# The process-weight product of a fused transformer block in two halves of its columns, each in a PSUM bank of its own

### Which function is being tuned?

```python
input_acts = gelu(jnp.einsum('bsd,nd->bsn', x, input_patterns))
input_acts_seq = input_acts.mean(axis=1)
top_input_acts, top_input_idx = jax.lax.top_k(input_acts_seq, k_input)      # 256 of 2048
input_repr = jnp.zeros((B, n_input), x.dtype).at[brow, top_input_idx].set(top_input_acts)
process_acts = gelu(jnp.einsum('bn,pn->bp', input_repr, process_input_weights))   # 1024 outputs
top_process_acts, top_process_idx = jax.lax.top_k(process_acts, k_process)  # 128 of 1024
process_weights = jax.nn.softmax(top_process_acts, axis=-1)
aggregated_value = jnp.einsum('bk,bkd->bd', process_weights, process_values[top_process_idx])
output_acts_seq = gelu(jnp.einsum('bd,od->bo', aggregated_value, output_input_weights))
top_output_acts, top_output_idx = jax.lax.top_k(output_acts_seq, k_output)  # 256 of 2048
out_per_seq = jnp.einsum('bk,bkm->bm', top_output_acts, output_patterns[top_output_idx])
```

### What was edited?

The 256 columns of each column group are computed in two halves of 128. All 16 input tiles of the first half go into the bank ps_s[0], then all 16 of the second half into ps_s[1]. That makes 256 matmuls of 128 columns where there were 128 of 256, each with its own weight load. Each half raises the semaphore `proc_ps`; ACT copies each half to its half of `part`, and PE waits for each half ahead of its transpose. The filler matmul stays between the product and the transposes. Both banks are already set to zero ahead of the product in the kernel before (`zeroed`).

```diff
-            act.wait_ge(proc_ps, 1)
-            act.activation(part[:], ps_s[0][:, 0:E], ACT.Copy).then_inc(part_ready, 1)
+            for h in range(2):
+                act.wait_ge(proc_ps, h + 1)
+                act.activation(part[:, h * P:(h + 1) * P], ps_s[h][:, 0:P], ACT.Copy).then_inc(part_ready, 1)
             act.wait_ge(pa_ps, 1)
...
             pe.wait_ge(zeroed, 2)
-            for j in range(JIN):
-                for c in range(4):
-                    last = mm(ps_s[0][32 * c:32 * c + B, 0:E], masked[:, j:j + 1], wp_sb[:, j, c * E:(c + 1) * E],
-                              j == 0, j == JIN - 1)
-            last.then_inc(proc_ps, 1)
+            for h in range(2):
+                for j in range(JIN):
+                    for c in range(4):
+                        at = c * E + h * P
+                        last = mm(ps_s[h][32 * c:32 * c + B, 0:P], masked[:, j:j + 1], wp_sb[:, j, at:at + P],
+                                  j == 0, j == JIN - 1)
+                last.then_inc(proc_ps, 1)
 
 
             keep_busy(1)
-            pe.wait_ge(part_ready, 1)
-            for k in range(2):
-                last = pe.transpose(ps_t[:, k * P:(k + 1) * P], part[:, k * P:(k + 1) * P], ident)
+            for h in range(2):
+                pe.wait_ge(part_ready, h + 1)
+                last = pe.transpose(ps_t[:, h * P:(h + 1) * P], part[:, h * P:(h + 1) * P], ident)
             last.then_inc(pa_ps, 1)
```

### What does the profiler show before the change?

The page is one execution under the profiler, slowest core; times in us unless marked ns, Lnnn a source line. Parts: engine busy times, 40 slices in busy tenths (PEclk is TensorE's granted clock), DMA queues, the critical chain, the costliest instruction groups (busy, mean ns, idle before and its releaser), DMA issues.

```text
span 185.9 us, 4575 instructions; the slowest of 8 cores (181.5 to 185.9 us)
## 1 busy us (share of the span) xinstructions
PE 167.5 (90%) x1732; PEld 117.7 (63%) x1732; DVE 108.2 (58%) x398; ACT 86.0 (46%) x240; POOL 43.1 (23%) x77
## 2 busy tenths in 40 slices
PE   6876699999999999999999999999689988888891
PEld 2333479889897898877888888886334333334360
DVE  4186988989989898854505006300675028727643
ACT  3075456777797977885256654545000033010000
POOL 5050202838274473624062110000000000000000
PEclk9999799999999999999999999999879999969998
DMA  6999800000000000000000049999999820000003
GB/s 146 228 319 298 341 19 2 5 0 4 0 4 4 4 0 5 0 4 0 0 4 0 0 58 269 311 353 315 335 330 323 281 72 0 5 0 4 0 4 113
DMA packets 10741, 19.33 MB, mean 104 GB/s; under 512 B 1200, under 2 KB 7776, under 8 KB 10336
## 3 DMA queue, kind: packets, MB, share of 16 engines
q1 hardware_dynamic: 10368, 18.79, 32.2%
q10 hardware_dynamic: 352, 0.25, 0.5%
HBM read 18.51 MB, written 0.52 MB: 102 GB/s over the span
## 4 chain that ended last, share of the span: by engine, by line
PE 76%; DVE 9%; DMA 6%; issue 3%; SPq 2%; ACT 1%; DVEq 0%
PE ps_f L783 34%; PE ps_s L783 11%; PE ps_o L783 10%; PE ps_qk L783 7%; DMA x_all<-x 6%; PE ps_v L783 4%; DVE reached L1543 4%; PE ps_t L876 3%; PE ps_t L783 2%; PE ps_f L876 2%; DVE flags L1567 1%; PE ps_v L1042 1%; PE ps_t L1181 1%; PE ps_qk L876 1%; SPq L496 1%
## 5 line engine op out<-in xcount | busy, mean ns | idle before, releaser
L641 ACT ACTIVATE ps_f<-ps_f 128x512 f32<-128x512 f32 x31 | 18.1, 583 | 21.4 <-PE ps_f L783 21.4
L783 PE MATMUL ps_f<-h_hi,pat_hi 128*128 128x512 f32 x62 | 24.6, 397 | 0.0
L783 PE MATMUL ps_f<-h_hi,pat_lo 128*128 128x512 f32 x62 | 24.2, 391 | 0.0
L783 PE MATMUL ps_f<-h_lo,pat_hi 128*128 128x512 f32 x62 | 24.2, 390 | 0.0
L783 PEld LDWEIGHTS ps_f<-reached,ones_b 128*128 128x128 bf16 x320 | 10.0, 97 | 18.6 <-DVE reached L1543 16.3
L783 PE MATMUL ps_t<-filler,ones_b 128*128 128x512 bf16 x59 | 18.9, 402 | 0.5 <-ACT oa L775 0.3
L783 PE MATMUL ps_f<-reached,ones_b 128*128 128x15 bf16 x320 | 12.2, 171 | 6.1 <-DVE reached L1543 5.8
L545 POOL TENSOR_TENSOR rstd<-var_eps,nhalf 128x1 f32<-128x1 f32 x16 | 8.8, 552 | 28.1 <-DVE var_eps L1213 28.1
L783 PEld LDWEIGHTS ps_f<-h_hi,pat_lo 128*128 128x128 f32 x62 | 11.6, 188 | 2.5
L783 PEld LDWEIGHTS ps_f<-h_hi,pat_hi 128*128 128x128 f32 x62 | 11.6, 188 | 2.4
L783 PEld LDWEIGHTS ps_f<-h_lo,pat_hi 128*128 128x128 f32 x62 | 11.6, 188 | 2.2
(11 more groups left out here) (234 smaller groups left out, 374.4 us busy)
## 6 DMA issues: line engine op xcount, KB each, us to landing
wp_sb<-wp_t SPq DMA_DIRECT2D x2, 4096.0 KB, 23.1
pat_raw<-pat_t SPq DMA_DIRECT2D x1, 2048.0 KB, 10.2
outpat_sb<-outpat SPq DMA_DIRECT2D x1, 2048.0 KB, 18.2
wmod_sb<-wmod SPq DMA_DIRECT2D x1, 1024.0 KB, 10.7
wout_sb<-wout_t SPq DMA_DIRECT2D x1, 1024.0 KB, 17.5
wmod_sb<-wmod SPq DMA_DIRECT2D x1, 512.0 KB, 6.4
x_all<-x SPq DMA_DIRECT2D x1, 512.0 KB, 11.4
pv_sb<-pv SPq DMA_DIRECT2D x1, 512.0 KB, 13.8
```

Source lines behind the costliest of these rows:

```text
L641: act.activation(group_bank(n)[:, :], group_bank(n)[:, :], ACT.Gelu, accum_out=acc[:, b, j, half:half + 1]).then_inc(gelu_done, 1)
L783: return pe.matmul(out_ap, lhsT, rhs, start=start, stop=stop, skip_group_check=True)
```

### How long did it take before?

| | |
|---|---|
| time, median of 2 runs | 187.73 us (187.17 to 188.29) |
| the profiled execution's own time | 187.68 us |
| its span on the slowest core (core 6) | 185.9 us |
| spans of the eight cores | 181.5 to 185.9 us |
| PE busy | 167.5 us (90%) |
| DVE busy | 108.2 us (58%) |
| ACT busy | 86.0 us (46%) |
| input transfers | 18.79 MB in the queue of SyncE and ACT |

### Did it help?

Run time went up by 1.5%.

The changed kernel takes 190.81 us (median of 11 runs) against 187.72 us (median of 10 runs) of the kernel before. The ratio is 1.015, with a 95% interval of 1.0111 to 1.019: about 2.8 us slower, clear of noise. The ratio compares only executions outside a slower state, in which one die runs at a lower granted clock, so it differs a little from the ratio of the medians.

What follows compares the result with a forecast made beforehand. TensorE and the short hand-over behind it were taken to set the time. A loss of 0.1 us in the matmuls less 0.16 us won behind them gave about -0.1 us: 187.7 us, no measurable change, range 186.9 to 188.6 us.

Steps and rivals of the forecast that it cites:

- instruction supply: TensorE's product with the process weights: two or three stops for instructions would cost about 1 us, giving 188.7 us; no separate chance.
- the hand-over: Copy, two transposes and gelu behind the product: at most 0.16 us won, the first transpose staying on the path.
- the pitch of the short matmuls: Product with the process weights: 256 matmuls at 27 ns, 6.9 us against 6.8 us, about 0.1 us of loss.

### Why was the prediction wrong?

The forecast was 187.7 us, in a range of 186.9 to 188.6 us; the kernel took 190.81 us.

**The main cause: TensorE ran out of instructions inside the product.** TensorE's instructions come in blocks of 16 KB, which here hold 128 pairs of weight load and matmul. The change doubles the number of matmuls in the product from 128 to 256, so that a second block boundary, behind matmul 203, falls into it, and it halves the time in which TensorE uses up a block, from 128 x 53 = 6.8 us to 128 x 27 = 3.5 us. The fetch of the next block is late beside the input transfers, of which 1.2 to 2.4 MB a core still ran during the product: on core 1 it began 3.5 us after the boundary behind matmul 75, landed 1.1 us later, and TensorE went on another 1.5 us after that. So every core stops behind matmul 203, for 1.91 to 2.81 us. With the transfers held back until the product was done, the same change ran at 1.0007 (0.9958 to 1.0055) of the kernel before, without a stop. The 256 short matmuls alone, in one bank and with one copy, ran at 1.0216 (1.0132 to 1.03), with the stop in the same place.

**The sum on two cores.** On core 3 the product grew from 7.09 to 9.44 us, 2.35 us, and 0.24 us came back behind it (below): +2.1 us. On core 6 a product without a stop, 7.09 us, compares with 11.29 us: the stop of 2.46 us, and 1.3 us more because the last 53 matmuls had a granted clock of 0.53 after it. The time is that of the slowest core; the measured 1.5% of 187.7 us, 2.8 us, lies between the two.

**The step that failed: instruction supply was named as the way to the other side, but left out of the sum and priced too low.** The sum had two terms, 0.1 us of loss in the matmuls and 0.16 us of gain in the hand-over. The prediction had seen the kernel before stop for 0.36 us with "issue" as the only reason on its slowest core, and took two or three such stops, 1 us, as a rival outside the sum, at 188.7 us, which is already above its own range. It priced a repeat of the stop as seen. It should have priced the time that was left. On core 0 of the kernel before, which showed no stop, the block needed behind matmul 75 had landed at 142.77 us, and TensorE reached it at 144.21 us: 1.4 us, where it otherwise takes 1.3 to 1.6 us from a landing to going on, so nothing was to spare. Up to that point the change makes the matmuls 2 us faster, and for a whole block 3.3 us. One stop of 1.91 to 2.81 us came, and on all eight cores. The slower clock behind it, up to 1.3 us, had no term either.

**The step that held: the pitch of the short matmuls.** Forecast were 27 ns each, taken from the product with the output patterns, and 0.1 us of loss. With the transfers away the product took 7.17 us against 7.09 us, and 7.17 less a last matmul of 0.27 us over 255 is 27 ns.

**The step that was mis-sized: the hand-over.** The prediction granted the hand-over (the copies by ScalarE, the two transposes and the gelu) at most 0.16 us, because both transposes stand behind a filler matmul, and held that the first transpose would stay on the path. From the last matmul's end to the start of the gelu the kernel before took 150.47 - 149.49 = 0.98 us (core 1), the changed one 150.75 - 150.01 = 0.74 us (core 3), and the shorter last matmul gives another 0.11 us that is already in the product's length. The filler moved forward with the end of the product, and the first transpose did overlap the copy of the second half: the transposes began at 150.17 us, and that copy ran from 150.06 to 150.34 us. The prediction had let the product's end move and the filler stand. The gain is too small to show in the whole time: with the transfers held back, the changed kernel had the short hand-over (0.76 us on core 1) and no stop, and ran at 1.0007 of the kernel before. Two copies behind an unchanged product gave 147.67 - 146.74 = 0.93 us from the product's end to the gelu (core 1) and a ratio of 1.001 (0.9971 to 1.0049), so most of the 0.24 us needs the early first half.

**What stays open.** The runs tell that bulk transfers delay the fetch, not where in the path it waits. The Trainium skill, "DMA: Bandwidth & Descriptors", section Queues, rings and completion order, states that each DMA engine takes turns between the queues that have work, packet by packet. A fetch that only took its turn would be expected soon after it is asked for; on core 1 no instruction packet was recorded for 3.5 us, while the queue of the input transfers moved 617 packets and kept the 16 DMA engines busy for only 50% of the time. The measurement decides for the delay, and its place was not tried. Nor was it tried whether the core's own transfers or those of the other cores matter, since all cores held theirs back together; one fetch, on core 0 of the changed kernel with the transfers held back, began 1.8 us late before that core's own transfers had started.

### What carries over to other kernels?

Before splitting matmuls, count instructions against time: where a stretch of short matmuls runs beside bulk transfers, look for the instruction queue in the DMA view, and compare the time in which TensorE uses up a block with the time from the boundary to where work can go on. Here that is 3.5 us against some 6 us with transfers (3.5 + 1.1 + 1.5, core 1). Without them it is an estimated 2.8 us: 0.2 us to the start of the fetch and 1.1 us for it, both measured on core 1, and the same 1.5 us behind the landing. A single short "issue" stop in the slowest core is a sign that this margin is used up, and its length says little about the next one. If short matmuls are wanted, the transfers can go behind them where their data is needed late: moving the three loads behind the unsplit product cost nothing (ratio 0.9979, 0.9919 to 1.004). In this kernel that only takes the loss away; the split with the loads moved was no faster than the kernel before (1.0007).

### What did the runs show of the hardware?

- A fetch of PE's instructions is one packet of 16 KB, which took 0.9 to 1.1 us in the eight stops of the changed kernel. It began 3.3 to 4.1 us after matmul 75 was reached with input transfers running, and 0.1 to 0.7 us after it without them. PE went on 1.3 to 1.6 us after the packet had landed, on every core of the two kernels with 256 matmuls and the transfers in place.
- The stop can cost twice. After 2.46 us of idle PE on core 6, the granted clock in the next 3 us was 0.53, and 53 matmuls took 3.00 us for 1.70 us. After 1.91 us on core 3 it stayed at 1.00.
- Four column groups side by side issue matmuls of one stationary column at 27 ns for 128 columns of float32 and at 53 ns for 256, each with its own weight load: halving the width cost 0.08 us in the whole product (7.17 us against 7.09 us).
